# A two-layer graph attention block rewritten: score weights, softmax, precision of the attended features and engine orders

### What is the reference?

```python
h = relu(layernorm(x))                     # x: 64 graphs x 128 nodes x 256
def gat(h, adj, W, a):                     # layer 1: 4 heads of 256; layer 2: one of 256
    Wh = h @ W
    f1, f2 = Wh @ a[:O], Wh @ a[O:]
    e = leaky_relu(f1[:, None] + f2[None, :], 0.01)
    e = where(adj > 0, e, -1e9)
    return softmax(e, axis=-1) @ Wh
h1  = elu(gat(h, adj, W_heads, a_heads))   # 128 x 1024 for each graph
o   = elu(gat(h1, adj, W_out, a_out))      # 128 x 256
y   = relu(o @ w1 + b1) @ w2 + b2 + o
out = x + layernorm(y) * ln_gamma + ln_beta
```

### What was edited?

All four heads' score weights are small TensorE products, and nothing in the queue of loads waits for them any more. The leaky ReLU is applied by ScalarE (Prelu) as it leaves PSUM, and one VectorE reduction gives all maxima of a tile; the mask is always added by TensorE. h and the probabilities are no longer split: `G` is one fp32 matmul. W_out is transposed and multiplied with a_out on TensorE (`WoT`, `Wo2_`), and becomes 258 columns wide, so the layer-2 projection gives the scores too. Copies out of PSUM may be on either engine, h1 has two sets of buffers, and every order is new.

```diff
-BY_PE = 2
-WARM = (13, 19, 1, 4, 3, 5, 2, 1, 1, 6, 5, 1, 4, 2, 4, 3)
+BY_PE = 4
+WARM = (21, 1, 9, 3, 1, 1)
 PE_ORDER:
+    warm0@0 hT0@0 wa0@1 warm1@0 F0@2 warm2@0 S0@3 hT1@4 warm3@0 F1@5 warm4@0 hT2@6 S1@7 F2@0 WoT0@1 WoT1@2 WoT2@3
+    WoT3@4 PT0@5 S2@6 S3@7 Wo2_0@1 G0@0 G1@2 hT3@3 PT1@4 hT4@5 F3@6 G2@7 F4@1 G3@3 S4@4 S5@5 PT2@6 S6@1 S7@0 PT3@2
+    W0@6 W1@7 W2@4 G4@3 G5@5 PT4@1 G6@2 G7@0 W3@6 G8@7 Na0@3 Na1@1 W4@5 PT5@2 G9@4 W5@0 W6@6 Nb0 Nb1 W7@5 R0@2 PT6@0
...
 ACT_ORDER:
+    LNr0 hTe0 Fh0 whH0 whH1 LNr1 whH2 Su0 LNr2 Fh1 Se0 Su1 Fh2 WoTe0 WoTe1 WoTe2 WoTe3 Se1 Su2 Su3 LNr3 LNr4 Se2 Fh3
+    Se3 Fh4 Gh0 Gh1 Gh2 PTe2 Gh3 Su4 Su5 Su6 PTe3 Se4 Su7 Wn0 Wn1 We0 We1 Gh4 Wh0 Wn2 Gh5 Gh6 We2 Gh7 Se5 Wn3 Wh2
...
 # SyncE: order of the loads
-            load_wheads_t(0)
-            sp.dma_start(a_all, a_heads_row[BY_PE:H] ...)
-            load_wheads(2); load_wheads_t(1); load_wheads(3); load_x(1); adj; load_wheads(0); load_wheads(1); load_x(2); ao_all
-            sp.wait_ge(wa_sum, (H - BY_PE) * KF * 2)
+            for h in range(H):
+                load_wheads_t(h)
+            adj; load_x(1); load_x(2); load_wheads(0); load_wheads(1); load_x(3); load_wheads(2); load_wheads(3); ao_cols
             W_out in two halves, then the rest of x, w1, w2 and the vectors
...
 # TensorE
+            def turn_wout(i):
+                for j in range(KH // 2):
+                    mm = pe.transpose(psum[:, j * P:(j + 1) * P], wo_f[:, half * KH // 2 + j, o * P:(o + 1) * P], ident[:])
+            def wout_a(_):
+                for k in range(KH):
+                    mm = whole(psum[:, 2 * k:2 * k + 2], [(wout_t[:, o, k * P:(k + 1) * P], ao_cols[:, o, :]) for o in range(KO)])
             def attend(n):
-                three(free_bank(f"G{n}")[:], [(h_h[:, t, cols], h_l[:, t, cols], pt_h[:, t % 2, :], pt_l[:, t % 2, :])])
+                pe.matmul(free_bank(f"G{n}")[:], h_f[:, t, k * P:(k + 1) * P], pt[:, t % 2, :], start=True, stop=True)
             def score_tile2(u):
+                for b in range(count):
+                    f2 = in_turn(wh2, UNITS2[u])[:, b, O2 + 1:O2 + 2]
+                    mm = pe.matmul(psum[:, b * P:(b + 1) * P], f2.to_broadcast([P, P]), ident[:], start=False, stop=(b == count - 1))
...
 # ScalarE
-                act.activation(u[:, t % 2, :, :] ..., bank_of[f"S{t}"][:], ACT.Relu, scale=1 / LEAKY - 1)
+                act.activation(z[:, t] ..., bank_of[f"S{t}"][:], ACT.Prelu, alpha=LEAKY)
 # VectorE
-                for k in range(H):
-                    minus_leaky(z[:, t, k, :], bank_of[f"S{t}"][:, k * P:(k + 1) * P], u[:, t % 2, k, :], z_min[:, t, k:k + 1], s_min)
+                dve.tensor_reduce(z_shift[:, t, :], z[:, t, :, :], AX_X, ALU.max, negate=True)
-            def scores2(t):            # two dots of each graph with a_out
-            def wheads_a(h):           # four dots of each of two heads with a_heads
```

More of the change, by code:

```diff
@@ L13 @@
 ACT = mybir.ActivationFunctionType
+AX_X = mybir.AxisListType.X
 AX_XY = mybir.AxisListType.XY
@@ L90, in gat_kernel @@
     NU1, NU2 = len(UNITS1), len(UNITS2)
-    assert N == P and H == 4 and F == O1 == O2 == D == 256 and B == GP * NP and NP >= 3
+    OS = O2 + 2
+    assert N == P and H == BY_PE == 4 and F == O1 == O2 == D == 256 and B == GP * NP and NP >= 3
     assert sum(c for _, c in UNITS1) == sum(c for _, c in UNITS2) == B
@@ L197, in gat_kernel @@
-        products = elu_exp[:].bitcast(BF16)
-        wout_f = [t.rearrange("p h (o c) -> p (h o) c", o=OB) for t in (elu_exp[:], elu_out[:, 2:4])]
         adj_i = z2[:, 0, :].bitcast(I32)
+        wout_t = ot[:].rearrange("p b f -> p (b f)").rearrange("p (o f) -> p o f", o=KO)
         x_loaded = [sem(f"x_loaded{n}") for n in range(NU1)]
[L204 to L207, removed]
+        wheads_loaded, wt_loaded = ([sem(f"{t}_loaded{h}") for h in range(H)] for t in ("wheads", "wt"))
@@ L209, in gat_kernel @@
+        wout_loaded = [sem(f"wout_loaded{n}") for n in range(2)]
+        a_loaded, ao_loaded, ffn_loaded, adj_loaded, vec_loaded, out_stored = (
+            sem(t) for t in ("a_loaded", "ao_loaded", "ffn_loaded", "adj_loaded", "vec_loaded", "out_stored"))
         idle_ready, patterns, consts, mask_ready, zeros = (
             sem(t) for t in ("idle_ready", "patterns", "consts", "mask_ready", "zeros"))
-        wa_mm, wa_sum, wa_ready = (sem(t) for t in ("wa_mm", "wa_sum", "wa_ready"))
+        wa_mm, wa_ready, wot_mm, wo2_mm, wo2_ready = (sem(t) for t in ("wa_mm", "wa_ready", "wot_mm", "wo2_mm", "wo2_ready"))
@@ L221, in gat_kernel @@
-        w_mm, w_neg, w_exp, w_elu = (sem(f"w_{t}") for t in ("mm", "neg", "exp", "elu"))
[L223 to L227, removed]
@@ L229, in gat_kernel @@
-        ot_mm, ot_read = (sem(f"ot_{t}") for t in ("mm", "read"))
-        m_mm, m_relu = (sem(f"m_{t}") for t in ("mm", "relu"))
-        ma_mm, ma_relu = (sem(f"ma_{t}") for t in ("mm", "relu"))
+        ht_mm, f_mm, f_high, f_low = (sem(t) for t in ("ht_mm", "f_mm", "f_high", "f_low"))
+        s_mm, s_leaky, s_shift, s_exp, s_inv = (sem(f"s_{t}") for t in ("mm", "leaky", "shift", "exp", "inv"))
+        pt_mm, g_mm, g_high, g_low = (sem(t) for t in ("pt_mm", "g_mm", "g_high", "g_low"))
+        w_mm, w_neg, w_exp, w_elu = (sem(f"w_{t}") for t in ("mm", "neg", "exp", "elu"))
@@ L233, in gat_kernel @@
+        n_mm = sem("n_mm")
+        r_mm, r_leaky, r_shift, r_exp, r_inv, r_prob = (sem(f"r_{t}") for t in ("mm", "leaky", "shift", "exp", "inv", "prob"))
+        p2_mm, o_mm, o_neg, o_exp_done, o_elu = (sem(t) for t in ("p2_mm", "o_mm", "o_neg", "o_exp_done", "o_elu"))
+        ot_mm, ma_mm, mb_mm = (sem(t) for t in ("ot_mm", "ma_mm", "mb_mm"))
         y_mm, y_sum, y_stats, y_aggr, y_var, y_rstd, y_nbias, y_norm, y_gamma, y_done, y_centred, y_last = (
@@ L258, in wait_step @@
             eng.wait_ge(signals[engine], n)
-        def split_h(n):
-            return tuple(graphs(t, UNITS1[n]) for t in (h_f, h_h, h_l))
         def split_h1(n):
-            return elu_out[:, n % 4, :], flat(h1_h[:, n % H, :, :]), flat(h1_l[:, n % H, :, :])
+            p, head = divmod(n, H)
+            return elu_out[:, n % 4, :], flat(h1_h[:, p % 2, head, :, :]), flat(h1_l[:, p % 2, head, :, :])
         def split_wheads(h):
@@ L270, in split_wout @@
         def split_wout(h):
-            mine = slice(h * OB, (h + 1) * OB)
-            raw = wout_f[h // 2][:, (h % 2) * OB:(h % 2 + 1) * OB, :]
-            return raw, wo_h[:, mine, 0:O2], wo_l[:, mine, 0:O2]
+            return tuple(t[:, h * OB:(h + 1) * OB, :] for t in (wo_f, wo_h, wo_l))
         def normal_parts(t):
             return z[:, t, :, :], z_inv[:, t, :].unsqueeze(2).to_broadcast([P, H, P])
[L279 to L284, removed]
         def residual_parts(n):
@@ new lines, in wait_turned_h, with wait_probs, wait_turned_wout, wait_projected2 @@
+        def wait_turned_h(eng, n):
+            eng.wait_ge(ht_mm, n + 1)
+        def wait_probs(eng, t):
+            eng.wait_ge(pt_mm, t + 1)
+            if t >= 2:
+                eng.wait_ge(g_mm, KF * (t - 1))
+        def wait_turned_wout(eng, i):
+            eng.wait_ge(wot_mm, i + 1)
+        def wait_projected2(eng, t):
+            eng.wait_ge(n_mm, t + 1)
+            if t >= 2 * GP:
+                eng.wait_ge(o_mm, unit_of(UNITS2, t - 2 * GP) + 1)
+        def wait_probs2(eng, u):
+            first, count = UNITS2[u]
+            eng.wait_ge(p2_mm, u + 1)
+            if first + count > 2 * GP:
+                eng.wait_ge(o_mm, unit_of(UNITS2, first + count - 1 - 2 * GP) + 1)
@@ new lines, in wait_turned_o, with wait_mlp, wait_wheads, wait_wout @@
+        def wait_turned_o(eng, u):
+            eng.wait_ge(ot_mm, u + 1)
+        def wait_mlp(eng, u, d):
+            eng.wait_ge((ma_mm, mb_mm)[d], u + 1)
+            eng.wait_ge(vec_loaded, 64)
+        def wait_wheads(eng, h):
+            eng.wait_ge(wheads_loaded[h], 16)
+        def wait_wout(eng, h):
+            eng.wait_ge(wout_loaded[h // 2], 16)
+            eng.wait_ge(wo2_ready, 1)
+        def wait_h1(eng, n):
+            eng.wait_ge(w_elu, n + 1)
+            p = n // H
+            if p >= 2:
+                eng.wait_ge(n_mm, GP * (p - 1))
@@ L308, in load_x @@
                 sp.dma_start(graphs(x_in, UNITS1[n]), graphs(x_n, UNITS1[n])).then_inc(x_loaded[n], 16)
-            load_x(0)
-            with nc.allow_non_contiguous_dma("a few score weights for each partition"):
-                sp.dma_start(a_cols[:], a_heads).then_inc(a_loaded, 16)
             def load_wheads(h):
@@ L320, in load_wheads_t @@
                              ).then_inc(wt_loaded[h], 16)
-            load_wheads_t(0)
-            sp.dma_start(a_all, a_heads_row[BY_PE:H].unsqueeze(0).to_broadcast([P, H - BY_PE, 2, O1])).then_inc(a_all_loaded, 16)
-            load_wheads(2)
-            load_wheads_t(1)
-            load_wheads(3)
+            load_x(0)
+            with nc.allow_non_contiguous_dma("a few score weights for each partition"):
```

(129 more changed lines are left out.)

501 lines of the change are left out of this document (195 added, 306 removed).

### What did one profiled run look like?

One profiled execution on the slowest core, in us unless ns is written; L12 is line 12 of the kernel. 1 busy time (PEld: TensorE's weight loads), 2 busy tenths in 40 slices (PEclk: granted clock), 3 DMA queues, 4 the chain that ended last, 5 costly groups with the idle time before them and its releaser, 6 DMA issues.

```text
span 136.3 us, 2374 instructions; the slowest of 8 cores (132.7 to 136.3 us)
## 1 busy us (share of the span) xinstructions
PE 120.6 (88%) x749; PEld 98.9 (73%) x749; DVE 102.0 (75%) x308; ACT 87.0 (64%) x230; POOL 73.0 (54%) x71
## 2 busy tenths in 40 slices
PE   6833998829999999989999999999999999999930
PEld 2224436516776896979999999999999998777820
DVE  6206995499888999999989668893658557676583
ACT  3203215754799979996998466975599463857600
POOL 5304746398649799787346503373303210586682
PEclk9985569985699999999999999999999999999998
DMA  2889539930000000000000000000000000002204
GB/s 54 118 188 334 174 78 280 305 75 0 0 2 0 0 0 5 2 0 0 2 5 0 0 0 5 2 0 0 0 5 0 0 0 2 5 0 77 77 0 154
DMA packets 6732, 6.65 MB, mean 49 GB/s; under 512 B 832, under 2 KB 6464, under 8 KB 6720
## 3 DMA queue, kind: packets, MB, share of 16 engines
q1 hardware_dynamic: 6720, 6.50, 17.5%
HBM read 5.45 MB, written 1.05 MB: 48 GB/s over the span
## 4 chain that ended last, share of the span: by engine, by line
PE 57%; DVE 17%; DMA 12%; ACT 4%; issue 3%; SPq 2%; POOL 2%; POOLq 1%; ACTq 0%; DVEq 0%
PE bank L391 12%; DMA z<-in_L_gnn_W_heads_dram 6%; PE bank L382 6%; DMA x_in<-in_x_dram 6%; PE bank L384 6%; PE bank L383 6%; PE bank L495 5%; PE bank L497 5%; PE bank L496 5%; PE bank L569 5%; DVE elu_exp L905 4%; DVE g_l L738 2%; DVE z L768 2%; DVE h_h L929 2%; PE bank L458 2%
## 5 line engine op out<-in xcount | busy, mean ns | idle before, releaser
L1041 POOL TENSOR_TENSOR h_l<-elu_out,h_h 128x512 fp32r<-128x512 f32 x11 | 15.0, 1366 | 23.0 <-DVE h_h L929 12.6
L569 PE MATMUL bank<-idle_in 128*128 128x512 bf16 x74 | 24.7, 476 | 1.2 <-DVE idle_in L883 1.2
L382 PE MATMUL bank<-g_h,wheads_h 128*128 128x256 f32 x64 | 18.5, 289 | 0.6 <-DVE g_l L738 0.6
L495 PE MATMUL bank<-wout_h,h_h 128*128 128x256 f32 x64 | 18.6, 291 | 0.0
L384 PE MATMUL bank<-g_h,wheads_l 128*128 128x256 f32 x64 | 17.9, 280 | 0.0
L383 PE MATMUL bank<-g_l,wheads_h 128*128 128x256 f32 x64 | 17.9, 279 | 0.0
L497 PE MATMUL bank<-wout_h,h_l 128*128 128x256 f32 x64 | 17.8, 278 | 0.0
L496 PE MATMUL bank<-wout_l,h_h 128*128 128x256 f32 x64 | 17.8, 278 | 0.0
L569 PEld LDWEIGHTS bank<-idle_in 128*128 128x128 bf16 x74 | 8.5, 119 | 11.3 <-issue 6.9
L613 ACT ACTIVATE z<-z,z_min 128x128 f32<-128x128 f32 x32 | 12.4, 398 | 2.2 <-DVE z_min L768 2.2
L821 DVE SCALAR_TENSOR_TENSOR elu_out<-elu_exp,bank 128x512 f32<-128x512 f32 x16 | 10.8, 682 | 3.9 <-ACT elu_exp L646 3.7
(11 more groups left out here) (122 smaller groups left out, 332.3 us busy)
## 6 DMA issues: line engine op xcount, KB each, us to landing
z<-in_L_gnn_W_heads_dram SPq DMA_DIRECT2D x4, 256.0 KB, 8.3
x_in<-in_x_dram SPq DMA_DIRECT2D x3, 256.0 KB, 7.7
out_dram<-z SPq DMA_DIRECT2D x3, 256.0 KB, 2.2
u<-in_W_heads_T_dram SPq DMA_DIRECT2D x2, 256.0 KB, 7.4
z<-in_a_heads_row_dram SPq DMA_DIRECT2D x1, 512.0 KB, 8.2
elu_exp<-in_L_gnn_W_out_dram SPq DMA_DIRECT2D x1, 512.0 KB, 5.4
elu_out<-in_L_gnn_W_out_dram SPq DMA_DIRECT2D x1, 512.0 KB, 6.7
w_f<-in_L_gnn_w_dram SPq DMA_DIRECT2D x2, 256.0 KB, 7.1
```

The source lines that it names most:

```text
L382: pe.matmul(psum, lh, rh, start=(k == 0), stop=False)
L495: pe.matmul(psum, h1_h[:, head, o, cols], wo_h[:, k, :], start=(k == 0), stop=False)
L569: pe.matmul(psum[:], idle_in[:, 0:P], idle_in[:], start=True, stop=True)
L1041: pool.tensor_tensor(place, value, high_part.bitcast(F32), ALU.subtract).then_inc(done["pool"], 1)
```

### What were the times without the change?

| | before |
|---|---|
| profiled execution, time | 138.1 us |
| span of the slowest core | 136.3 us (others from 132.7) |
| TensorE (PE) busy | 120.6 us, 88% |
| VectorE (DVE) busy | 102.0 us, 75% |
| ScalarE (ACT) busy | 87.0 us, 64% |
| GpSimd (POOL) busy | 73.0 us, 54% |
| warm-up matmuls on zeros | 74, 24.7 us |
| table loads of ScalarE | 1, 1283 ns |
| chain that ended last | PE 57%, DVE 17%, DMA 12% |

### What was predicted before the run?

The prediction took the end as the start of TensorE's dense stretch plus TensorE's work behind it, with ScalarE limiting that start after the change; -6.0 - 4.0 + 1.9 + 3.0 = -5.1 us gave 133.4 us, range 129.5 to 138.0.

### Did it help?

The kernel now needs 4.0% less time.

The rewritten kernel takes 133.02 us (median of four runs, 132.62 to 133.75) against 138.57 us for the kernel before on the same chip: a ratio of 0.960, with a 95% interval of 0.956 to 0.965. The profiled execution's span is 131.3 us.

A forecast was written before the change was run, and what follows sets the result against it.

The forecast's parts named there:

- The score-weight dots and the held loads: Before the first head projection: third x load, queued behind VectorE's dots, made TensorE's dense stretch late; freed, loads end about 19 us.
- ScalarE as the new limit: Before the first ELU read: about 31 us of ScalarE work sets that read at 43 to 45 us, projection about 39.5.
- the front: Up to the first head projection: TensorE's dense stretch starts about 39.5 us instead of 45.5, 6.0 us less.
- TensorE's work behind the first projection: From the first head projection on: 4.0 us less warm-ups, 1.9 more for G, 3.0 more waits.
- tail warm-ups: TensorE's tail: warm-up matmuls fall from 19 to 1, at 0.22 us each, 4.0 us less.
- new waits: Behind the first projection: ScalarE keeps nearly all its work and meets a denser TensorE; 3 us allowed.
- The 1.9 us for G: Behind the first projection: fp32 G takes 0.86 us instead of 0.71; 1.9 us more for 12 products.
- The 4.0 us: TensorE's tail: time saved by cutting warm-up matmuls from 19 to 1, counted fully as 4.0 us less.
- The closing chain: Behind TensorE's last work, taken as the second MLP product ending at 128.4 us: the last chain, 7.9 us, stays.
- The strong counter-case: Layer-1 scores: Prelu between Exp calls forces some 16 ScalarE table loads at 1.28 us, 20 us, time about 150; slower overall: 0.11.
- The sum: Whole kernel: -6.0 - 4.0 + 1.9 + 3.0 = -5.1 us, giving 133.4 us.

### Why the forecast time was right though steps of it were not

**The main cause.** The kernel got faster because TensorE reaches its dense stretch earlier. Its first head projection starts at 41.45 instead of 45.52 us on the slowest core, 4.1 of the 5.0 us between the profiled spans, because its list up to there, with real work from 19 us on, now stands behind no load and no other engine. Behind the projection only 0.9 us came: TensorE's own stretch to its last MLP product fell from 85.2 to 81.9 us on every core, and the closing work of the other engines behind it grew from 5.5 to 7.9 us.

That TensorE's list sets the projection is shown on the new kernel: with 3.3 us of small products taken out of it the projection came 3.1 us and the end 2.9 us earlier. The new order needs the early loads and the light VectorE: holding the loads of W_out and the later x until 17.5 us made it 9.6 us longer, and giving VectorE 19.6 us of useless reductions, in blocks behind each score tile's maxima, made it 14.9 us longer.

On the old kernel no part alone gave the measured 5.5 us (138.57 to 133.02). As ratios to the old kernel: loads of x freed 0.9996, all loads freed 1.005, no warm-up matmuls in the tail 0.998, unsplit fp32 G 0.995. The lighter softmax gave the most, 0.983 or 2.4 us; with fp32 G added in the old order that was gone again, 1.003, with TensorE busy 15.9 of the 16 us ahead of its projection and 15 warm-up matmuls of its old list, 4.2 us, on the chain from 30.7 us on. So the rest lies in what no run took alone: the new orders, and with them the early loads, the score weights and W_out's score columns on TensorE, and the second set of buffers for h1. How the 5.5 us divide among these was not isolated.

Part of the 4.1 us is the granted clock. The old kernel's slowest core had 0.62 from 29 to 38 us, where five of its eight cores had 1.00. On the median core the projection moved from 43.7 to 40.8 us, by 2.9. The forecast had no term for the clock.

**The score-weight dots and the held loads.** The forecast said that the dense stretch was late because a load of x was queued behind VectorE's dots, and called it the third; it is the fourth of five. It is on the old chain, 7.74 us long, but with the last two loads of x issued ahead of the dots the time stayed (ratio 0.9996), and so did the first head projection, at 45.4 us. This step failed. A wait on the chain is not yet what sets the end: with it gone, the load of W_out took its place. With W_out freed too, the projection stayed at 45.5 us, but W_out landed no earlier than before, so what an early W_out is worth in the old kernel stays open. In the new kernel TensorE took W_out up at 21.6 us without a wait. The dots' own price has a second part. In the old trace five of the eight dots took 0.41 us each, and the three beside a GpSimd subtraction 1.48. The Trainium skill, page "SBUF — State Buffer", section "Who interferes with whom", says that VectorE and GpSimd share one pair of ports as an exclusive lock; these two durations agree.

**ScalarE as the new limit.** This step failed. The first ELU read did come in the forecast span of 43 to 45 us, at 44.5, but not for the forecast reason: from 20 to 40 us ScalarE is busy 14.0 us, TensorE 20.0, and the first projection starts at 41.45 us, not at 39.5. Its list up to there holds 1.75 us of transposes of W_out, 3.5 us of its products with a_out and the masks of all eight score tiles; none of that was in the forecast's sum. With most of the small products gone the projection came at 38.4 us. So the front gave 4.1 us where 6.0 were forecast, 2.9 on the median core.

**TensorE's work behind the first projection.** Forecast was +0.9 us: 4.0 less by tail warm-ups, 1.9 more by fp32 G, 3.0 more by new waits. Measured is -3.3 (85.2 to 81.9 us). The failing term is the waits: TensorE waits only 0.5 us in that stretch, twice for ScalarE in the tail, where the old kernel waited 0.8 us. That is 3.3 of the 4.2 us by which the sum missed. The 1.9 us for G held: the old kernel with the softmax part needs 84.5 us for the stretch, with fp32 G added 86.4; fp32 G alone lengthened it by only 0.8 us. The 4.0 us are what the matmuls took of TensorE, not what they cost: taken out of the old kernel alone they shortened the stretch by 1.9 us, and the time stayed, ratio 0.998, as the close grew by 1.4 to 1.7 us. Not in the sum at all: two score tiles of layer 1 and the transposes for two tiles of probabilities now stand ahead of the projection, about 1.8 us by their distances in the old chain (0.23 us for each of the four score matmuls, 0.11 for each of the eight transposes). What makes up for the rest of this was not traced.

**The closing chain.** The forecast took the work that ends at 128.4 us for the second MLP product and let 7.9 us follow unchanged. It is the first product; the last ends at 130.8, with 5.5 us behind it. After the change 7.9 us follow, 2.4 more. Some 1.4 to 1.7 of it is shown: the old kernel without its tail warm-ups has 7.2 us there too, as TensorE's last product comes earlier and the work of the other engines behind it does not. In the new trace VectorE's last step, 0.48 us before, takes 1.44 beside GpSimd's last addition, and the last stores follow in 4.1 us instead of 2.1. Part of that is this execution's last store: SyncE's wait for it is 2.6 us, and 1.4 us in the old kernel and in the rewritten kernel with its loads held, where 6.8 us follow the last product.

**The strong counter-case** did not come: one table load of 1.28 us before and one after, so Prelu between Exp calls costs no load here.

**The sum.** Forecast -5.1 us, measured -5.5 (profiled spans -5.0). The front gave 1.9 us less than forecast, the stretch behind it 4.2 us more, the close took 2.4 us that were not forecast. The time was hit because these cancel, and that is luck.

### What carries over to other kernels?

When several engines are each nearly full in a stretch, relief of one can hand the limit to the next, and fillers that were nearly free in the old order can come onto the path: look at every engine's list in that stretch and lighten and reorder them together. Moving small work onto an engine that idles is free only until that engine is the limit; here 3.3 us of it then cost about 3 us. Fillers at the end of a list can be nearly free as well: here TensorE ended 1.9 us earlier without them and the kernel didn't. Where the time is that of the slowest core, compare the cores before a chain is read: here the first projection of the old kernel came up to 3.7 us later on one core than on another, with the same program, and latest where the granted clock was lowest.

### What did the runs show of the hardware?

In the rewritten kernel with its loads held, the slowest core waited 5.1 us for W_out and its first projection came 10.2 us later. Its clock fell twice: after the wait, and again from about 37 us on, though TensorE was never idle in between. Windows of 2 us (busy us of PE, PEld, DVE, ACT, POOL, then the granted clock):

```profile
28.00:30.00 2.00, 2.00 (x11) 2.00 (x11) 0.00 (x0) 0.86 (x2) 0.00 (x0) 0.50 0.87 284
34.00:36.00 2.00, 2.00 (x21) 2.00 (x20) 0.53 (x5) 1.58 (x3) 1.62 (x3) 1.00 0.00 0
40.00:42.00 2.00, 2.00 (x5) 0.86 (x4) 0.07 (x1) 1.81 (x9) 1.85 (x2) 0.50 0.01 4
```

A granted clock of 0.50 is the lower of TensorE's levels, 1.2 GHz instead of 2.4. The Trainium skill, page "TensorE: Matmul & The Clock Gate", section "What's actually happening", says that the slow clock is the default and activity releases it; the first fall agrees with that. The second does not follow from it: TensorE was busy 2.00 of 2.00 us in every window from 28 us on. It came while TensorE ran 32 products of two columns, from 34.0 to about 38 us. On cores 3 and 5, with the same program and waits of 3.2 and 3.5 us, the clock stayed at 0.96 or more from 28 to 52 us.

The rewritten kernel without any such wait shows the second kind alone. TensorE's 3.5 us of two-column products end at 29.1 us; it is busy throughout, and yet the next window has 0.63. Without 30 of those 32 records the same window has 1.00. Windows 29.0 to 32.5 us of the two, the rewritten kernel first:

```profile
29.00:32.50 3.50, 3.50 (x11) 1.88 (x11) 1.77 (x5) 2.48 (x10) 1.50 (x2) 0.63 0.01 2
```

```profile
29.00:32.50 3.50, 3.01 (x16) 2.14 (x15) 3.50 (x7) 3.42 (x16) 2.51 (x2) 1.00 0.01 5
```

The four records of G at 29.1 us took 2.70 us in the first, 1.72 at full clock elsewhere. The clock fell so on six of the eight cores (0.55 to 0.70 from 28.5 to 32 us) and on none in the kernel without the 30 records; but cores 1 and 3 ran the same products and kept 1.00, core 1 here:

```profile
29.00:32.50 3.50, 3.50 (x22) 2.49 (x22) 2.28 (x6) 1.90 (x7) 1.18 (x2) 1.00 0.01 2
```

The other 32 two-column products of this kernel, those of the heads' score weights, end at 12.0 us, and the next 3.5 us had a clock of 0.52 to 0.79 on all eight cores. So such a run of small products can be followed by a low clock with TensorE never idle, but needn't be; what decides it was not tried.

Finally, loads of W_out issued at 12.2 instead of 17.8 us landed at 26.15 instead of 24.5, with nothing held back ahead of them. The core's DMA engines were busy 97% of the time from 10 to 20.6 us, so the earlier issue only queued.
